# Cross-attention on one core: two V projections and two slices of Wo move from the prologue into empty steps of the first iteration

## The chip, the cores and the metric

The kernel runs on one core of a Trainium2 chip. The metric is the device time of one execution, in microseconds. Engines are called by their short names: PE is TensorE, ACT ScalarE, DVE VectorE, POOL GpSimd, and SP the SyncE whose queue issues the DMAs.

## What is computed

One cross-attention layer with a residual and a layer norm, for 8 batches of 224 query rows `x` and 750 context rows, width 512, 16 heads of 32, all in float32:

```python
q = (queries @ Wq.T + bq)   # (B, 224, 512), split into 16 heads
k = (keys @ Wk.T + bk)      # keys = values = ctx, (B, 750, 512)
v = (values @ Wv.T + bv)
att = softmax(q @ k.T / sqrt(32))
out = (att @ v) @ Wo.T + bo
out = queries + out
out = (out - mean) / sqrt(var + 1e-05) * gamma + beta
```

## The kernel before

**Tiling.** A batch is worked off in an iteration of 32 steps, that is 4 units (groups of 4 heads) of 8 steps. In a step PE computes the scores of the next step's head and query half (L523, `scores`), of which DVE takes the row maxima (L793, `row_max`). One unit later PE computes the scores again with the keys on the partitions, in twelve pieces (L547), and ACT takes the exponentials (L690). Two units later comes the visit: in the second step of a unit PE multiplies the exponentials with V (L563) and with a column of ones (L589, on sums that POOL makes), into a bank of PSUM. The PSUM bank that the visit uses is one of the two task banks.

**Tasks.** Each other step holds one task on PE: a transpose of a block of tokens (`ctxT`, `xT`), a projection of 12 matmuls (`K`, `Q`, `V`), or an output projection (`O`). The tables `OWN` (this batch), `NEXT` (the next batch) and `OUTPUT` (the batch before) give the task of each step by hand. In iteration 0 there is no batch before and no visit in the first two units, so its steps 1, 9, 18 and 21 hold neither task nor visit. A task writes the bank `s % 2` of `ps_task`; in the step behind it, it is saved. Transposes, K, Q and slices of W are split into two fp16 parts: ACT writes the high part (`high_part`), then DVE the low part (`save_task`). V is copied by DVE alone (L760), ahead of that step's row maximum; the other saves stand behind it. PE starts a task only when the task two steps before it, which used the same bank, is saved (L640, semaphore `task_saved`).

**Prologue.** Ahead of iteration 0 a list of 35 tasks (L91) transposes the weights ("W", a slice of 128 rows each) and computes what iteration 0 needs first. Its tasks go round six PSUM banks, four of which are those of the scores; the first scores wait until the last prologue task in one of these four is saved (L608). The weights land in `w_in`, a view of the memory of `probsT`, which the exponentials overwrite from iteration 0's second unit on. `y` holds the three biases for a while (`bias_rows`) and from iteration 1 on the output.

**SP's queue.** SP issues all DMAs in program order: the loads, then, once Q 0 is saved, the stacks of unit 0 (`fill_stack`, 4 parts for each of 4 heads, copies of `parts`, which the scores read), the tokens of batch 1, the rows, and after Q 1 the stacks of unit 1. With batch 0 the stacks of units 2 and 3 follow.

Of the kernel before, what the change touches and what calls it, by code (L numbers as in the profile page):

```python
# [12 lines left out]
DMA = 16  # L13


def build(nc, x, ctx_tokens, Wq, bq, Wk, bk, Wv, bv, Wo, bo, gamma, beta, out):
    B, NQ, D = x.shape
# [3 lines left out]
    P = 128  # L21
    DT = D // P
# [19 lines left out]
    PIECES_IN = ((0, 0), (0, 0), (1, 0), (2, 0), (2, 0), (2, 1), (1, 0), (2, 1),  # L42
                 (0, 0), (0, 0), (1, 0), (2, 1), (1, 0), (2, 1), (1, 0), (2, 1),
                 (0, 0), (0, 0), (2, 0), (2, 1), (1, 0), (2, 0), (2, 1), (1, 0)) + EVEN[3 * UNIT:]
    WARM_UP = 8
    KEEP_UP = 4
    MAX_SCALE = 1024.0
# [16 lines left out]
            16: ("ctxT", 4), 19: ("K", 1, 0), 20: ("ctxT", 5), 22: ("V", 1), 23: ("xT", 1), 24: ("K", 0, 1), 26: ("Q", 0),  # L64
            27: ("V", 2), 28: ("Q", 1), 29: ("K", 1, 1), 30: ("K", 2, 0), 31: ("K", 3, 0)}
    OUTPUT = {18: ("O", 0), 21: ("O", 1)}
    TASK_BANKS = 2
    VISIT_BANK = VISIT % TASK_BANKS
    EARLY_V = [t[1] for t in NEXT.values() if t[0] == "V"]
# [18 lines left out]
    assert UNIT + LOW_STEP < O_STEPS[0] and O_STEPS[1] < 2 * UNIT + HIGH_STEP  # L88
    STEP_OF = {t: s for s, t in {**OWN, **NEXT, **OUTPUT}.items()}
    SPLIT_KINDS = ("ctxT", "xT", "K", "Q", "W")  # L90
    prologue = [("W", "k", 0)] + [("ctxT", i) for i in range(3)] + [("xT", 0), ("xT", 1), ("W", "k", 1), ("W", "k", 2), ("K", 0, 0),  # L91
# [4 lines left out]
    PRO = len(prologue)  # L96
    PRO_BIASES = prologue.index(("K", 0, 0))

# [9 lines left out]
    def tasks_of(b):  # L108

        known = isinstance(b, int)  # L110
        found = dict(OWN) if not known or b < B else {}
        found.update(NEXT if not known or b < LAST else {})
        found.update(OUTPUT if not known or b > 0 else {})
        return found

    def is_last(u):
# [26 lines left out]
    def tasks_before(b):  # L143

        if isinstance(b, int):
            return PRO + sum(len(tasks_of(i)) for i in range(b))
        return PRO - len(OUTPUT) + (len(OWN) + len(NEXT) + len(OUTPUT)) * b

    def splits_before(b):
        return len([t for t in prologue if t[0] in SPLIT_KINDS]) + len([t for t in {**OWN, **NEXT}.values() if t[0] in SPLIT_KINDS]) * b  # L150

    def inputs_of(t):

# [10 lines left out]
    def saved_by(b, step):  # L164

        found = sorted(tasks_of(b))
        if step < 0:
            return -1 if step == -2 and not (isinstance(b, int) and b == 0) else 0
        return sum(s <= step for s in found)

    with ExitStack() as stack:
        def sb(name, shape, dt=F32):
            return stack.enter_context(nc.sbuf_tensor(name, shape, dt))
# [4 lines left out]
        def sem(name):  # L178
            return stack.enter_context(nc.semaphore(name))
# [32 lines left out]
        attn_parts = sb("attn_parts", [P, 2, UNITS, NQ], F16)  # L212
        resid = sb("resid", [P, 2, D])
        y = sb("y", [P, 2, D])
        stats = sb("stats", [P, 2, 6])
        mean_var = sb("mean_var", [P, 2, 2])
        var_eps = sb("var_eps", [P, 2])
# [6 lines left out]
        ident = sb("ident", [P, P])  # L224
# [1 line left out]


        ctx_loaded, x_loaded = [sem(f"ctx_loaded{i}") for i in range(2)], sem("x_loaded")
        w_loaded = {w: [sem(f"w{w}{f}_loaded") for f in range(DT if w == "k" else 1)] for w in "qkvo"}
        bias_loaded, rows_loaded, bias_turned = sem("bias_loaded"), sem("rows_loaded"), sem("bias_turned")  # L230
        resid_loaded = sem("resid_loaded")
        stacked = [[sem(f"stacked{g}_{h}") for h in range(HG)] for g in range(UNITS)]
# [124 lines left out]
        def _(sp):  # L357
            def load_ctx(b, half):
                tokens = dram(ctx_tokens, b).rearrange("(k p) d -> p k d", p=KP)
                tiles = slice(KT // 2 * half, KT // 2 * half + KT // 2)  # L360
                for part in CTX_PARTS:
                    sp.dma_start(ctx_in[part, tiles], tokens[part, tiles]).then_inc(ctx_loaded[half], DMA)
# [7 lines left out]
            def fill_stack(g):  # L370

                for h in range(HG):
                    rows_of_h = slice(DK * h, DK * h + DK)
                    for r, (q_part, k_part) in enumerate(SPLIT_ROWS):
                        to = slice(DK * r, DK * r + DK)
                        if q_part != k_part:
                            sp.dma_start(stacks[to, g, h, :], parts[rows_of_h, g, k_part, :]).then_inc(stacked[g][h], DMA)
                        else:
                            sp.dma_start(stacks[to, g, h, Kc], parts[rows_of_h, g, k_part, Kc]).then_inc(stacked[g][h], DMA)
                            sp.dma_start(stacks[to, g, h, Qc], parts[rows_of_h, g, 1 - q_part, Qc]).then_inc(stacked[g][h], DMA)  # L380
# [2 lines left out]
                sp.dma_start(dram(out, b).rearrange("(q p) d -> p q d", p=QP)[:, q], y[0:QP, q]).then_inc(stored, DMA)  # L383

            def load_w(w, W):
                sp.dma_start(w_in[:, "qkvo".index(w)], W.rearrange("(t p) d -> p t d", p=P)).then_inc(w_loaded[w][0], DMA)

            def load_wk_rows(f):
                sp.dma_start(w_in[:, "qkvo".index("k"), f], Wk[P * f:P * f + P]).then_inc(w_loaded["k"][f], DMA)

            load_wk_rows(0)
            load_ctx(0, 0)
# [5 lines left out]
            load_ctx(0, 1)  # L398
            load_w("q", Wq)
            load_w("v", Wv)  # L400
            load_w("o", Wo)
            sp.wait_ge(task_saved, prologue.index(("Q", 0)) + 1)
            fill_stack(0)
            for half in range(2):
                load_ctx(1, half)
            load_x(1)
            for name, v in (("gamma", gamma), ("beta", beta), ("bo", bo)):
                sp.dma_start(rows[name][0:QP], v.partition_broadcast(QP)).then_inc(rows_loaded, DMA)
# [57 lines left out]
        def _(pe):  # L466
# [12 lines left out]
            def task(t, n, bank, batch):  # L479

                kind = t[0]
                if kind == "ctxT":
                    pe.wait_ge(ctx_loaded[t[1] // (KT // 2)], DMA * len(CTX_PARTS) * (batch + 1))
                    for k in range(DT):
                        last = nc.tensor.transpose(bank[:, KP * k:KP * k + KP], ctx_in[0:KP, t[1], P * k:P * k + P], ident[0:KP, 0:KP])  # L485
                elif kind == "xT":
                    pe.wait_ge(x_loaded, DMA * (batch + 1))
                    for k in range(DT):
                        last = nc.tensor.transpose(bank[:, QP * k:QP * k + QP], x_in[0:QP, t[1], P * k:P * k + P], ident[0:QP, 0:QP])
                elif kind == "W":  # L490
                    if t[1] == "k" or t[2] == 0:
                        pe.wait_ge(w_loaded[t[1]][t[2]], DMA)
                    for k in range(DT):
                        last = nc.tensor.transpose(bank[:, P * k:P * k + P], w_in[:, "qkvo".index(t[1]), t[2], P * k:P * k + P], ident[:])
                elif kind == "O":
                    last = project_output(t[1], bank, range(UNITS), batch)
                else:

                    first, n_mm = True, 3 * DT
                    for k in range(DT):  # L500
                        for a, c in ((0, 0), (0, 1), (1, 0)):
                            if kind == "K":
                                g, half = t[1], t[2]
                                dst, lhsT, rhs = bank[:, 0:KH], wT["k"][:, a, k, P * g:P * g + P], ctxT[:, c, k, KH * half:KH * half + KH]
                            elif kind == "Q":
                                g = t[1]
                                dst, lhsT, rhs = bank[:, 0:NQ], wT["q"][:, a, k, P * g:P * g + P], xT[:, c, k, :]
                            else:
                                i = t[1]
                                dst, lhsT, rhs = bank[0:KP, :], ctxT[:, a, k, KP * i:KP * i + KP], wT["v"][:, c, k, :]  # L510
                            n_mm -= 1
                            last = nc.tensor.matmul(dst, lhsT, rhs, start=first, stop=(n_mm == 0))  # L512
                            first = False
                last.then_inc(task_ready, 1)
# [98 lines left out]
            def iteration(b, parity):  # L613
                tasks = iteration_tasks(b)
                before = tasks_before(b)
                for s in range(STEPS):
# [20 lines left out]
                    if s in tasks:  # L637
                        t, place, _ = tasks[s]

                        pe.wait_ge(task_saved, before + max([saved_by(b, s - TASK_BANKS) if not (isinstance(b, int) and b == B) else 0] + [tasks[STEP_OF[i]][1] + 1 for i in inputs_of(t)]))  # L640
                        visited = visit_before(b, s)
                        if visited is not None:
                            pe.wait_ge(attn_copied, visited + 1)
                        if isinstance(b, int) and b == B:
                            project_output(t[1], task_bank(b, s), [UNITS - 1], b - 1).then_inc(task_ready, 1)
                        else:
                            task(t, before + place, task_bank(b, s), batch_of(t, s, b))
# [330 lines left out]
```

## Time and profile before

| | us |
|---|---|
| runs (3) | 669.41, 670.51, 670.66; median 670.51 |
| the profiled execution | 670.35 |
| its span, first to last instruction | 668.5 |
| PE busy | 644.6 (96%) |
| DVE, ACT, POOL busy | 480.5, 334.2, 456.0 |

The span of the profile is 1.85 us shorter than the time of the same execution; times in the rows below are from the span's start. The prologue ends at about 39 us, iteration 0 at about 110. In the timeline, a row is a run of equal instructions on an engine: start, duration, engine, line, what it writes and reads, the count, and in brackets the idle time ahead of it with the instruction that ended the wait.

### The profile page before, as it was taken

To read this page: it belongs to the slowest core of one execution; us is meant where nothing else is said; L and a number is where in the kernel's file an instruction comes from. 1 tells how busy PE (TensorE), PEld (TensorE's weight loads), DVE (VectorE), ACT (ScalarE), POOL (GpSimd) and SP (SyncE) were. 2 spreads that over 40 slices of the span, in tenths; PEclk is the share of its full clock that TensorE was granted. 3 is DMA by queue.
4 is the path that set the end of the run, shared out by engine and by line. 5 is a ranking of instruction groups with operands and counts; after the bars stand their busy time and mean duration, and the time that the engine had idled before them with its cause. 6 is when DMAs were issued, how large, how long until landed. Compare 5 with 4: busy or idle time off the path is not lost.

```text
span 668.5 us, 15116 instructions
## 1 busy us (share of the span) xinstructions
PE 644.6 (96%) x5441; PEld 450.0 (67%) x5441; DVE 480.5 (72%) x680; ACT 334.2 (50%) x657; POOL 456.0 (68%) x458
## 2 busy tenths in 40 slices
PE   9999999999999999999999999999999999999893
PEld 8766676766777666776767667776677667665452
DVE  4676667778777686776767787776877777677775
ACT  4423645555455455554455554554555544555460
POOL 9302765876957688576858769576885868678942
PEclk9999999999999999999999999999999999999888
DMA  9383322231232223332133312322233201331010
GB/s 289 120 219 87 91 67 72 60 90 50 76 99 70 66 74 83 88 73 86 52 82 90 91 50 76 100 66 70 74 85 90 63 2 28 83 90 39 15 43 28
DMA packets 39562, 53.08 MB, mean 79 GB/s; under 512 B 13436, under 2 KB 25736, under 8 KB 39496
## 3 DMA queue, kind: packets, MB, share of 16 engines
q1 hardware_dynamic: 39496, 52.16, 29.2%
q8 instruction: 46, 0.75, 0.5%
q14 instruction: 20, 0.16, 0.1%
HBM read 24.52 MB, written 3.67 MB: 42 GB/s over the span
## 4 chain that ended last, share of the span: by engine, by line
PE 76%; POOL 12%; DVE 5%; issue 4%; ACT 2%; POOLq 0%; ACTq 0%; DVEq 0%
PE ps_task L512 34%; PE ps_scores L523 9%; PE ps_task L563 9%; PE ps_scoresT L547 8%; POOL pair_sums L902 6%; PE ps_task L475 6%; POOL head_sums L907 3%; POOL head_sums L910 2%; PE ps_scores L512 2%; PE ps_task L589 2%; ACT probsT L690 2%; DVE top L793 2%; PE ps_task L485 1%; DVE y L767 1%; DVE parts L755 1%
## 5 line engine op out<-in xcount | busy, mean ns | idle before, releaser
L793 DVE TENSOR_REDUCE top<-ps_scores 112x1 f32<-112x750 f32 x256 | 235.8, 928 | 115.6 <-PE ps_scores L523 114.5
L902 POOL TENSOR_TENSOR pair_sums<-probsT 125x672 f32<-125x672 f32 x122 | 199.1, 1632 | 163.5 <-ACT probsT L690 160.1
L690 ACT ACTIVATE probsT<-ps_scoresT 125x448 f32<-125x448 f32 x384 | 193.0, 545 | 156.8 <-PE ps_scoresT L547 153.9
L523 PE MATMUL ps_scores<-stacks 96*112 96x512 f16 (+1 forms) x512 | 126.6, 329 | 5.3 <-DVE top L793 4.1
L512 PE MATMUL ps_task<-wvT,ctxT 128*125 128x512 f16 x564 | 129.9, 380 | 0.8 <-DVE ctxT L757 0.7
L512 PE MATMUL ps_task<-ctxT,wkT 128*128 128x375 f16 x708 | 122.7, 323 | 0.1
L547 PE MATMUL ps_scoresT<-stacks 100*125 100x224 f16 x768 | 120.9, 264 | 2.0 <-ACT probsT L690 0.2
L547 PEld LDWEIGHTS ps_scoresT<-stacks 100*125 100x125 f16 x768 | 87.8, 138 | 35.0 <-ACT probsT L690 10.8
L512 PEld LDWEIGHTS ps_task<-wvT,ctxT 128*125 128x125 f16 x564 | 74.6, 136 | 40.0 <-DVE ctxT L757 0.9
L512 PEld LDWEIGHTS ps_task<-ctxT,wkT 128*128 128x128 f16 x708 | 68.7, 97 | 37.5 <-DVE v L760 0.5
L907 POOL TENSOR_TENSOR head_sums<-pair_sums 125x224 f32<-125x224 f32 x122 | 85.2, 698 | 10.4
L910 POOL TENSOR_TENSOR head_sums<-head_sums,pair_sums 125x224 f32<-125x224 f32 x122 | 80.9, 663 | 9.6
L563 PE MATMUL ps_task<-probsT,v 125*32 125x224 f32 x1488 | 81.3, 360 | 0.4 <-ACT attn_sums L698 0.4
L523 PEld LDWEIGHTS ps_scores<-stacks 96*112 96x112 f16 x512 | 59.2, 131 | 29.5 <-issue 18.3
L760 DVE COPY v<-ps_task 125x512 f32<-125x512 f32 x47 | 32.5, 692 | 43.1 <-PE ps_task L512 43.1
L563 PEld LDWEIGHTS ps_task<-probsT,v 125*32 125x32 f32 x1488 | 44.0, 110 | 27.9 <-issue 9.0
L672 ACT ACTIVATE parts<-ps_task,bk 128x375 f16<-128x375 f32 x59 | 33.8, 574 | 49.8 <-PE ps_task L512 49.8
L800 DVE RECIPROCAL recip<-attn_sums 128x112 f32<-128x112 f32 x64 | 53.5, 840 | 3.2 <-ACT attn_sums L698 3.2
L698 ACT COPY attn_sums<-ps_task 128x448 f32<-128x448 f32 x31 | 16.5, 533 | 71.7 <-PE ps_task L589 71.3
L475 PE MATMUL ps_task<-woT,attn_parts 128*112 128x512 f16 x192 | 44.3, 381 | 0.3
L512 PE MATMUL ps_task<-xT,wqT 128*128 128x224 f16 x360 | 39.4, 259 | 0.0
L755 DVE SCALAR_TENSOR_TENSOR parts<-ps_task,bk,parts 128x375 f16<-128x375 f32 x59 | 35.2, 597 | 1.0 <-ACT parts L672 1.0
(94 smaller groups left out, 592.0 us busy)
## 6 DMA issues: line engine op xcount, KB each, us to landing
stacks<-parts SPq DMA_DIRECT2D x256, 60.9 KB, 2.0
ctx_in<-in_ctx SPq DMA_DIRECT2D x16, 672.0 KB
stacks<-parts SPq DMA_DIRECT2D x128, 46.9 KB, 2.0
x_in<-in_x SPq DMA_DIRECT2D x8, 448.0 KB, 3.7
resid<-in_x SPq DMA_DIRECT2D x8, 448.0 KB, 3.8
out_y<-y SPq DMA_DIRECT2D x16, 224.0 KB, 2.3
stacks<-parts SPq DMA_DIRECT2D x128, 14.0 KB, 1.8
ctx_in<-in_ctx SPq DMA_DIRECT2D x16, 78.0 KB
```

Source lines behind the costliest of these rows:

```text
L475: last = nc.tensor.matmul(bank[0:QP, :], attn_parts[:, a, k, QP * q:QP * q + QP], wT["o"][:, c, k, :], start=(k == 0 and (a, c) == (0, 0)) ...
L512: last = nc.tensor.matmul(dst, lhsT, rhs, start=first, stop=(n_mm == 0))
L523: last = nc.tensor.matmul(ps_scores[0:QP, s % RING, keys], stacks[0:STACK_ROWS, g, h, NK + QP * q:NK + QP * q + QP], stacks[0:STACK_ROWS, ...
L547: last = nc.tensor.matmul(ps_scoresT[0:KP, piece % 2, NQ * i:NQ * i + NQ], stacks[:, g, h, KP * k:KP * k + KP], stacks[:, g, h, Qc], start ...
L563: last = nc.tensor.matmul(ps_attn[c:c + DK, 0:NQ], v[of_batch][0:KP, k, P * g + c:P * g + c + DK], probsT[0:KP, g % 2, h, k, :], start=(k ...
L690: nc.scalar.activation(probsT[0:KP, g % 2, h, 2 * j:2 * j + 2, :].rearrange("p k q -> p (k q)"), ps_scoresT[0:KP, piece % 2, 0:2 * NQ], AC ...
L755: nc.vector.scalar_tensor_tensor(dst, src, b16, high, ALU.add, ALU.subtract).then_inc(task_saved, 1)
L793: nc.vector.tensor_reduce(top[0:QP, g % 2, HG * q + h:HG * q + h + 1], ps_scores[0:QP, s % RING, 0:NK], AX.X, ALU.max).then_inc(top_ready, 1)
L800: nc.vector.reciprocal(recip[:, cols], attn_sums[:, 1, cols]).then_inc(recip_ready, 1)
L902: nc.gpsimd.tensor_tensor(pair_sums[0:KP], probsT[0:KP, g % 2, h, 0:3, :], probsT[0:KP, g % 2, h, 3:6, :], ALU.add).then_inc(pair_sums_rea ...
L907: nc.gpsimd.tensor_tensor(head_sums[0:KP, g % 2, h, :], pair_sums[0:KP, 0], pair_sums[0:KP, 1], ALU.add).then_inc(two_sums_ready, 1)
L910: nc.gpsimd.tensor_tensor(head_sums[0:KP, g % 2, h, :], head_sums[0:KP, g % 2, h, :], pair_sums[0:KP, 2], ALU.add).then_inc(head_sums_read ...
```

## The change

The last four tasks of the prologue's list go: Wo slice 2, V 1, Wo slice 3 and V 2. They become the table `FIRST`, which fills the steps 1, 9, 18 and 21 of iteration 0. Since the steps 18 and 21 come when `probsT` is already written with exponentials, the lower half of Wo is loaded into `y`, once the biases there have been turned. The first half of the tokens of batch 1 is loaded ahead of the stacks of unit 0. The iterations from 1 on hold the same instructions as before.

```diff
+    FIRST = {1: ("V", 1), 9: ("V", 2), 18: ("W", "o", 2), 21: ("W", "o", 3)}
...
-                ("W", "v", 2), ("W", "v", 3), ("K", 3, 0), ("W", "o", 0), ("V", 0), ("W", "o", 1), ("W", "o", 2), ("V", 1),
-                ("W", "o", 3), ("V", 2)]
+                ("W", "v", 1), ("Q", 1), ("W", "v", 2), ("W", "v", 3), ("K", 3, 0), ("W", "o", 0), ("V", 0), ("W", "o", 1)]
...
-        found.update(OUTPUT if not known or b > 0 else {})
+        found.update(OUTPUT if not known or b > 0 else FIRST)
...
+        wo_in = (w_in[:, 3, 0:WO_HALF], y[:])
...
-            load_w("o", Wo)
+            load_wo_half(0)
+            sp.wait_ge(bias_turned, 1)
+            load_wo_half(1)
             sp.wait_ge(task_saved, prologue.index(("Q", 0)) + 1)
+            load_ctx(1, 0)
             fill_stack(0)
-            for half in range(2):
-                load_ctx(1, half)
+            load_ctx(1, 1)
             load_x(1)
...
-                    if t[1] == "k" or t[2] == 0:
+                    if t[1] == "o":
+                        pe.wait_ge(wo_loaded[t[2] // WO_HALF], DMA)
+                    elif t[1] == "k" or t[2] == 0:
                         pe.wait_ge(w_loaded[t[1]][t[2]], DMA)
...
-                        pe.wait_ge(task_saved, before + max([saved_by(b, s - TASK_BANKS) if not (isinstance(b, int) and b == B) else 0] + [tasks[STEP_OF[i]][1] + 1 for i in inputs_of(t)]))
+                        pe.wait_ge(task_saved, before + max([saved_by(b, s - TASK_BANKS) if not (isinstance(b, int) and b == B) else 0] + [tasks[STEP_OF[i]][1] + 1 for i in (inputs_of(t) if s in NEXT else [])]))
```

The seam between prologue and iteration 0 on PE, before. `ident,probsT` is a slice of W (`probsT` holds `w_in`), `wvT,ctxT` a V, `ctxT,wkT` a K, `stacks` the scores (two matmuls for one step):

```order
L494 MATMUL ps_task<-ident,probsT 128x128 x4
L512 MATMUL ps_task<-wvT,ctxT 125x512 x12
L494 MATMUL ps_scores<-ident,probsT 128x128 x8
L512 MATMUL ps_scores<-wvT,ctxT 125x512 x12
L494 MATMUL ps_scores<-ident,probsT 128x128 x4
L512 MATMUL ps_task<-wvT,ctxT 125x512 x12
L523 MATMUL ps_scores<-stacks 112x512
L523 MATMUL ps_scores<-stacks 112x238
L523 MATMUL ps_scores<-stacks 112x512
L523 MATMUL ps_scores<-stacks 112x238
L512 MATMUL ps_task<-ctxT,wkT 128x375 x12
```

The same place on PE in the changed kernel, from Wo slice 0 to the task of step 1:

```order
L507 MATMUL ps_task<-ident,probsT 128x128 x4
L525 MATMUL ps_task<-wvT,ctxT 125x512 x12
L507 MATMUL ps_scores<-ident,probsT 128x128 x4
L536 MATMUL ps_scores<-stacks 112x512
L536 MATMUL ps_scores<-stacks 112x238
L536 MATMUL ps_scores<-stacks 112x512
L536 MATMUL ps_scores<-stacks 112x238
L525 MATMUL ps_task<-ctxT,wkT 128x375 x12
L536 MATMUL ps_scores<-stacks 112x512
L536 MATMUL ps_scores<-stacks 112x238
L525 MATMUL ps_task<-wvT,ctxT 125x512 x12
```

The first scores now follow a slice of W that lies in a bank of the scores, and a V stands in step 1, behind K 2 and one pair of scores.

PE in steps 18 and 19 of iteration 0, before, from the sums of the visit to the task of step 19 (L547 are pieces):

```order
L589 MATMUL ps_task<-head_sums,ones 32x224 x4
L523 MATMUL ps_scores<-stacks 112x512
L523 MATMUL ps_scores<-stacks 112x238
L547 MATMUL ps_scoresT<-stacks 125x224 x4
L523 MATMUL ps_scores<-stacks 112x512
L523 MATMUL ps_scores<-stacks 112x238
L547 MATMUL ps_scoresT<-stacks 125x224 x4
L512 MATMUL ps_task<-ctxT,wkT 128x375 x12
```

and in the changed kernel:

```order
L602 MATMUL ps_task<-head_sums,ones 32x224 x4
L536 MATMUL ps_scores<-stacks 112x512
L536 MATMUL ps_scores<-stacks 112x238
L560 MATMUL ps_scoresT<-stacks 125x224 x4
L507 MATMUL ps_task<-ident,y 128x128 x4
L536 MATMUL ps_scores<-stacks 112x512
L536 MATMUL ps_scores<-stacks 112x238
L560 MATMUL ps_scoresT<-stacks 125x224 x4
L525 MATMUL ps_task<-ctxT,wkT 128x375 x12
```

The slice of Wo, read from `y`, stands between the pieces of step 18 and the scores of step 19. In step 21 the other slice stands at the same place.

SP's queue behind the loads of Wq and Wv in the changed kernel, up to the first head's stack of unit 0:

```order
L394 DMA probsT<-in_L_xattn_Wo 128x2x512
L394 DMA y<-in_L_xattn_Wo 128x2x512
L366 DMA ctx_in<-in_ctx 112x3x512
L366 DMA ctx_in<-in_ctx 13x3x512
L383 DMA stacks<-parts 32x750
L384 DMA stacks<-parts 32x224
L381 DMA stacks<-parts 32x974 x2
```

Before, one load of Wo (`128x4x512`) stood there with the stacks right behind it; the two token loads came after the fourth head's stack, with the other half's.

## Rows read from the trace of the kernel before

**Rows 1.** The page, busy time, share of the span and instructions of each engine.

```profile
PE 644.6 (96%) x5441; PEld 450.0 (67%) x5441; DVE 480.5 (72%) x680; ACT 334.2 (50%) x657; POOL 456.0 (68%) x458
```

**Rows 2.** PE's timeline, end of the prologue: start, duration, engine, line, instruction, count.

```profile
32.76 1.04 PE L494 MATMUL ps_scores<-ident,probsT 128*128 128x128 f32 x8
33.63 2.75 PE L512 MATMUL ps_scores<-wvT,ctxT 128*125 128x512 f16 x12
36.22 0.60 PE L494 MATMUL ps_scores<-ident,probsT 128*128 128x128 f32 x4
36.66 2.75 PE L512 MATMUL ps_task<-wvT,ctxT 128*125 128x512 f16 x12
39.24 0.80 PE L523 MATMUL ps_scores<-stacks 96*112 96x512 f16 x4
40.20 2.09 PE L512 MATMUL ps_task<-ctxT,wkT 128*128 128x375 f16 x12
```

**Rows 3.** Timelines of ACT and DVE, saves of the last prologue tasks.

```profile
36.85 0.60 ACT L674 ACTIVATE woT<-ps_scores 128x512 f16<-128x512 f32 x1 [2.38 <-PE ps_scores L494]
...
37.49 0.69 DVE L753 SCALAR_TENSOR_TENSOR woT<-ps_scores,woT 128x512 f16<-128x512 f32 x1 [0.38 <-ACT woT L674]
39.45 0.69 DVE L760 COPY v<-ps_task 125x512 f32<-125x512 f32 x1 [1.27 <-PE ps_task L512]
```

**Rows 4.** PE's timeline, iteration 0: step 2's task, scores of unit 1, step 10's task.

```profile
44.16 0.65 PE L485 MATMUL ps_task<-ident,ctx_in 125*128 125x125 f32 x4 [1.23 <-DVE parts L755]
...
52.31 0.48 PE L523 MATMUL ps_scores<-stacks 96*112 96x512 f16 x2
...
58.77 0.65 PE L485 MATMUL ps_task<-ident,ctx_in 125*128 125x125 f32 x4 [0.88 <-DVE parts L755]
```

**Rows 5.** Timeline of all engines in steps 18 to 22 (PEld loads PE's weights).

```profile
76.57 0.48 PE L523 MATMUL ps_scores<-stacks 96*112 96x512 f16 x2
...
77.17 0.84 PE L547 MATMUL ps_scoresT<-stacks 100*125 100x224 f16 x4
77.60 0.19 PEld L547 LDWEIGHTS ps_scoresT<-stacks 100*125 100x125 f16 x2 [0.24 <-ACT probsT L690]
...
81.33 0.60 DVE L755 SCALAR_TENSOR_TENSOR parts<-ps_task,bk,parts 128x375 f16<-128x375 f32 x1
...
84.12 1.08 PE L512 MATMUL ps_task<-wvT,ctxT 128*125 128x512 f16 x4 [0.72 <-DVE ctxT L757]
```

**Rows 6.** SP's timeline, DMA issues.

```profile
6.97 1.40 SPq L386 DMA_DIRECT2D probsT<-in_L_xattn_Wo  x1
23.29 0.61 SPq L379 DMA_DIRECT2D stacks<-parts  x1
...
24.57 1.23 SPq L377 DMA_DIRECT2D stacks<-parts  x2
...
34.52 1.98 SPq L362 DMA_DIRECT2D ctx_in<-in_ctx  x4
...
39.62 1.22 SPq L377 DMA_DIRECT2D stacks<-parts  x2
...
71.82 10.08 SPq L362 DMA_DIRECT2D ctx_in<-in_ctx  x4
```

**Rows 7.** DMA issues 25.8 to 28.3, then 38.4 to 40.85: KB each, us to landing.

```profile
stacks<-parts SPq DMA_DIRECT2D x3, 60.9 KB, 2.0
...
stacks<-parts SPq DMA_DIRECT2D x1, 46.9 KB, 8.7
```

**Rows 8.** Stretches: busy time of PE, PEld, DVE, ACT, POOL, granted clock, DMA share, GB/s.

```profile
42.20:44.20 2.00, 0.77 (x6) 0.34 (x4) 1.55 (x3) 0.57 (x1) 0.00 (x0) 1.00 1.03 257
...
628.00:630.00 2.00, 1.05 (x5) 0.88 (x6) 2.00 (x3) 0.00 (x0) 1.92 (x3) 0.66 0.04 8
630.00:632.00 2.00, 2.00 (x13) 0.81 (x12) 2.00 (x4) 0.98 (x2) 1.92 (x3) 0.50 0.00 0
...
638.00:640.00 2.00, 2.00 (x28) 0.88 (x24) 1.99 (x2) 1.33 (x4) 1.92 (x2) 0.78 0.72 222
```

**Rows 9.** PE's timeline near the end, behind its longest stop.

```profile
628.95 0.84 PE L523 MATMUL ps_scores<-stacks 96*112 96x512 f16 x2 [2.47 <-DVE top L793]
```

More of the change, by code:

```diff
@@ L44, in build @@
                  (0, 0), (0, 0), (2, 0), (2, 1), (1, 0), (2, 0), (2, 1), (1, 0)) + EVEN[3 * UNIT:]
+    WO_HALF = DT // 2
     WARM_UP = 8
@@ L90, in build @@
     SPLIT_KINDS = ("ctxT", "xT", "K", "Q", "W")
-    prologue = [("W", "k", 0)] + [("ctxT", i) for i in range(3)] + [("xT", 0), ("xT", 1), ("W", "k", 1), ("W", "k", 2), ("K", 0, 0),
[4 rows of a table removed]
+    prologue = [("W", "k", 0), ("ctxT", 0), ("ctxT", 1), ("ctxT", 2), ("xT", 0), ("xT", 1), ("W", "k", 1), ("W", "k", 2),
[3 rows of a table added]
     PRO = len(prologue)
@@ L146, in tasks_before @@
             return PRO + sum(len(tasks_of(i)) for i in range(b))
-        return PRO - len(OUTPUT) + (len(OWN) + len(NEXT) + len(OUTPUT)) * b
+        return PRO + len(FIRST) - len(OUTPUT) + (len(OWN) + len(NEXT) + len(OUTPUT)) * b
     def splits_before(b):
-        return len([t for t in prologue if t[0] in SPLIT_KINDS]) + len([t for t in {**OWN, **NEXT}.values() if t[0] in SPLIT_KINDS]) * b
+        found = prologue + ([] if isinstance(b, int) and b == 0 else list(FIRST.values()))
+        return len([t for t in found if t[0] in SPLIT_KINDS]) + len([t for t in {**OWN, **NEXT}.values() if t[0] in SPLIT_KINDS]) * b
     def inputs_of(t):
@@ L228, in build @@
         ctx_loaded, x_loaded = [sem(f"ctx_loaded{i}") for i in range(2)], sem("x_loaded")
-        w_loaded = {w: [sem(f"w{w}{f}_loaded") for f in range(DT if w == "k" else 1)] for w in "qkvo"}
+        w_loaded = {w: [sem(f"w{w}{f}_loaded") for f in range(DT if w == "k" else 1)] for w in "qkv"}
+        wo_loaded = [sem(f"wo{i}_loaded") for i in range(2)]
         bias_loaded, rows_loaded, bias_turned = sem("bias_loaded"), sem("rows_loaded"), sem("bias_turned")
@@ L385, in load_w, with load_wo_half @@
             def load_w(w, W):
-                sp.dma_start(w_in[:, "qkvo".index(w)], W.rearrange("(t p) d -> p t d", p=P)).then_inc(w_loaded[w][0], DMA)
+                sp.dma_start(w_in[:, "qkv".index(w)], W.rearrange("(t p) d -> p t d", p=P)).then_inc(w_loaded[w][0], DMA)
+            def load_wo_half(half):
+                rows_in = Wo[P * WO_HALF * half:P * WO_HALF * (half + 1)].rearrange("(t p) d -> p t d", p=P)
+                sp.dma_start(wo_in[half], rows_in).then_inc(wo_loaded[half], DMA)
             def load_wk_rows(f):
-                sp.dma_start(w_in[:, "qkvo".index("k"), f], Wk[P * f:P * f + P]).then_inc(w_loaded["k"][f], DMA)
+                sp.dma_start(w_in[:, "qkv".index("k"), f], Wk[P * f:P * f + P]).then_inc(w_loaded["k"][f], DMA)
             load_wk_rows(0)
@@ L490, in task @@
                 elif kind == "W":
-                    if t[1] == "k" or t[2] == 0:
+                    if t[1] == "o":
+                        pe.wait_ge(wo_loaded[t[2] // WO_HALF], DMA)
+                    elif t[1] == "k" or t[2] == 0:
                         pe.wait_ge(w_loaded[t[1]][t[2]], DMA)
+                    rows_in = wo_in[t[2] // WO_HALF][:, t[2] % WO_HALF] if t[1] == "o" else w_in[:, "qkv".index(t[1]), t[2]]
                     for k in range(DT):
-                        last = nc.tensor.transpose(bank[:, P * k:P * k + P], w_in[:, "qkvo".index(t[1]), t[2], P * k:P * k + P], ident[:])
+                        last = nc.tensor.transpose(bank[:, P * k:P * k + P], rows_in[:, P * k:P * k + P], ident[:])
                 elif kind == "O":
```

4 rows, old and new, of the table prologue are left out of this document.

## The prediction

> **What bounds the kernel now.** Read the page's busy line first: TensorE (PE) is busy 96% of the span and no other engine over 72% [rows 1]. The chain that ended last says the same, so the time is about PE's own work plus the places where PE stands still, and a change that adds and removes no PE work can gain only at such places. The second view is therefore PE's timeline around the seam that the change touches, with the bracket that tells what PE waited for. The prologue runs PE without a gap [rows 2]. Behind it, in iteration 0, PE stops 1.23 us ahead of the task of step 2 and 0.88 us ahead of that of step 10, both times for VectorE (DVE) to save the task before it [rows 4]; a few shorter stops lie in steps 18 to 22 [rows 5]. These are the steps next to the empty slots 1, 9, 18 and 21.
>
> One reading aid: a matmul's shown end lies 0.17 us behind the moment at which the next may be issued (V 2 is issued at 36.66 and ends at 39.41, the next matmul starts at 39.24 [rows 2]). I count by issue times, so a stop is 0.17 us wider than its bracket: 1.40 and 1.05 us.
>
> **The change part by part.** The amount of PE, ScalarE (ACT) and DVE work stays; only places change. I follow the start of one instruction after the other.
>
> (a) Out of the prologue. V 1 takes 2.59 us (33.63 to 36.22), V 2 2.58 (36.66 to 39.24), Wo slice 3 0.44 (36.22 to 36.66), Wo slice 2 half of the 0.87 of its pair (32.76 to 33.63), 0.43 [rows 2]. Sum 6.04 us: PE has issued all of the shorter prologue at 33.20 in place of 39.24.
>
> (b) A new wait. The prologue now ends in Wo slice 1, whose bank is one of the four that the scores use, so the first scores wait until it is saved. A W slice is saved in two steps, ACT then DVE. The nearest rows are those of Wo slice 3: PE has issued it at 36.66, ACT works from 36.85, DVE from 37.49 for 0.69, to 38.18 [rows 3], and a release takes 0.04 more, as from that save of V 2 that ended at 40.14 to PE at about 40.20. That is 1.56 us. Below, the bound is the save of V 2, DVE alone: PE went on 0.96 us behind it (39.24 to 40.20) [rows 2, 3]. Above, a DVE that is still copying V 0 adds its 0.69: 2.25. I take 1.56, as it is the same operation, and V 0's copy starts more than half a microsecond before the slice leaves ACT. First scores at 34.76: 4.48 us early. Behind this wait stands all of PE's queue.
>
> (c) An old wait goes. K 2 of step 0 waited for the save of V 2, 0.96 us behind the first scores [rows 2]; the two pairs of scores alone need 0.66. Gain 0.30: 4.78 us early.
>
> (d) V 1 in step 1 costs 2.58 and stands where PE waited 1.40: 1.18 us are given back. 3.60 early at step 2.
>
> (e) V 2 in step 9: 2.58 against 1.05 hidden, 1.53 given back. 2.07 early at step 10.
>
> What could be late next there is DVE: each copy of V (0.69 [rows 3]) comes ahead of a row maximum. I take nothing for it, because that maximum is wanted only two scores later, behind a whole K or V task; the bound is 0.69 for both together.
>
> (f) Wo slices 2 and 3 in steps 18 and 21, 0.44 us of PE each. In step 19 the second pair of pieces waits for ACT until 77.60 whatever PE does; PE has the scores before it done by 76.90 [rows 5], so 0.44 more only moves the first pair from 77.17 to 77.34. In step 21 the slice may start when K 1's save ends at 81.93 (81.33 + 0.60); behind it V 1 of the next batch waits for DVE until 84.12, with 0.72 us of idle PE [rows 5]. So I put both at nothing; if the cover fails they cost 0.87. Their saves add 0.60 us to ACT and 0.69 to DVE in steps 19 and 22 [rows 3]; they are queued behind the pieces or maxima that PE waits for first.
>
> (g) SP's queue. The wait for the turned biases stands where SP had nothing to issue from 8.37 to 23.29 [rows 6], and nothing stands between it and that later wait but half of Wo. The first half of the next tokens now goes ahead of the stacks of unit 0, 2 of the 4 issues that took 1.98 us: 0.99 us later for these stacks, and all behind them as before. Landing is bounded by 2.0 us, the usual, and 8.7, behind a full queue [rows 7]. The last part of the first stack was issued at about 25.2, so now at 26.2, and lands at 28.2 to 34.9, against 34.76: cost 0 to 0.1. For unit 1 the last part is issued at 40.2 as before and landed at 48.9; its scores, at 52.31 [rows 4], move to 48.7. Cost 0 to 0.2, and the queue there is shorter by half a batch of tokens (768,000 bytes by the shapes), so I take 0 twice.
>
> Sum: −6.04 + 1.56 − 0.30 + 1.18 + 1.53 = −2.07 us. The profiled execution took 670.35, so 668.28; the median of the three runs is 0.16 higher, so I forecast **668.4**. Nothing later in the program is tied to an absolute time: SP, which issues at its own pace up to there, waits for PE from 71.82 on (10.08 us for four issues that else take 1.98 [rows 6]), so the whole rest should slide. With the bounds, best 1.56 to 0.96: 667.8; worst +0.69, +0.87 and +0.3: 670.3.
>
> **A place where the clock decides.** PE's granted clock is 1.00 (2.4 GHz) through the 1.23 us stop at 42.9, but after the 2.47 us stop that ended at 628.95 it fell to 0.50 (1.2 GHz) until about 639 [rows 8, 9]. The new wait is 1.56 by issue, 1.39 in the bracket's measure, so far nearer to the stop that cost nothing.
> The Trainium skill (TensorE: Matmul & The Clock Gate, What's actually happening) says that half rate is the default and that only activity keeps the full rate, a rule that speaks against a change which opens a new hole in a gapless stretch. By the row the sum stays at 668.4; by that rule at its worst the time is the first rival's.
>
> **The rivals.**
> 1. Slower: the new wait at 33.2 costs the clock. The stretch in which it was low near the end took away (1 − 0.66)·2 + 4·0.50·2 + (1 − 0.78)·2 = 5.1 us of full-rate time (six rows of 2 us, 628 to 640) [rows 8]. After the seam PE is just as much the bound, so 668.4 + 5.1 = 673.5. It decides from 4.1 us at half rate on (2.07 doubled). For it: the stop is longer than that of 1.23. Against it: PE is gapless for the 30 us before it. 7%.
> 2. The cover fails: the W slices are not hidden and the V copies push a maximum: 668.4 + 0.87 + 0.69 = 670.0. For it: DVE is on the chain at 84.12. 10%.
> 3. The transfers: stacks land at the late bounds, 668.4 + 0.3 = 668.7. For it: landing of 8.7. 8%.
> 4. It doesn't do what it says: the head start is used up by something that keeps its own pace (SP, POOL), and the end stays at 670.5. For it: up to 71.82 SP issues without regard to PE. Against it: its transfers land ahead of their use by the margins in (g), and from 71.82 it follows PE [rows 6]. 8%.
> 5. The fall of the clock near the end depends on when the stop comes; shifted by 2 us it could stay away: 668.4 − 5.1 = 663.3. Against it: the runs before lie within 1.25 us, so none of them differed by that much. 5%.
>
> **How the numbers follow.** The forecast gets the remaining 62%. A measurement of this kernel can tell about 0.2% (1.3 us) from no change, so faster means below 669.2. Faster: the forecast but for a little (0.60), rivals 3 and 5 (0.13), a sliver of rival 2 (0.02): 0.75. Slower: rival 1 and a little: 0.08. The rest, 0.17, is the same. The range 667.4 to 670.5 takes in the bounds of (b), (e), (f), (g) and rivals 2 to 4, and leaves out rivals 1 and 5 and a few per cent.
>
> **What would show it.** In the changed profile: first scores at about 34.8 with PE idle some 1.4 us before them, released by DVE's save of woT; V tasks straight behind the scores in steps 1 and 9; no idle PE ahead of the tasks of steps 2 and 10; steps 18 to 22 as long as before; the last task of iteration 0 two microseconds earlier than before, and this distance kept to the end. The forecast is wrong if the first scores wait for stacks, if PE's clock falls at 33, if new waits on DVE come up in steps 3 to 12, or if the distance shrinks later.

## The result and the profile after

The changed kernel took 668.16 us (median of 22 runs, 665.29 to 671.03) against 671.26 us before (22 runs, 667.98 to 676.68). The ratio is 0.9952 with a 95% interval of 0.9934 to 0.9969: faster by 0.3 to 0.7%. The forecast was 668.4 us and a gain of 2.07 us, a ratio of 0.9969, which lies at the edge of that interval. The profiled execution took 668.14 us with a span of 666.2, 2.3 us shorter than the span before.

The busy line of the page, which answers to [rows 1]. PE does the same work in a shorter span:

```profile
PE 643.4 (97%) x5441; PEld 450.2 (68%) x5441; DVE 480.2 (72%) x680; ACT 333.6 (50%) x657; POOL 455.9 (68%) x458
```

PE's timeline of the changed kernel, from Wo slice 0 to the task of step 2 (V 0 between the slices is left out), and the task of step 10 (start, duration, engine, line, instruction, count, idle time ahead). It answers to [rows 2] and [rows 4]:

```profile
29.84 0.60 PE L507 MATMUL ps_task<-ident,probsT 128*128 128x128 f32 x4
...
32.87 0.60 PE L507 MATMUL ps_scores<-ident,probsT 128*128 128x128 f32 x4
34.88 0.84 PE L536 MATMUL ps_scores<-stacks 96*112 96x512 f16 x4 [1.41 <-DVE woT L766]
35.56 2.08 PE L525 MATMUL ps_task<-ctxT,wkT 128*128 128x375 f16 x12
37.48 0.48 PE L536 MATMUL ps_scores<-stacks 96*112 96x512 f16 x2
37.81 2.75 PE L525 MATMUL ps_task<-wvT,ctxT 128*125 128x512 f16 x12
...
40.72 0.59 PE L495 MATMUL ps_task<-ident,ctx_in 125*128 125x125 f32 x4
...
56.83 0.59 PE L495 MATMUL ps_task<-ident,ctx_in 125*128 125x125 f32 x4
```

The brackets ahead of the tasks of steps 2 and 10 are gone (1.23 and 0.88 us before); in their place stands one of 1.41 us ahead of the first scores, and DVE's save of `woT` ends it. The saves themselves, ACT first, then DVE, answer to [rows 3]:

```profile
33.51 0.60 ACT L687 ACTIVATE woT<-ps_scores 128x512 f16<-128x512 f32 x1 [2.40 <-PE ps_scores L507]
...
34.14 0.69 DVE L766 SCALAR_TENSOR_TENSOR woT<-ps_scores,woT 128x512 f16<-128x512 f32 x1 [0.37 <-ACT woT L687]
```

PE's timeline in steps 18 to 22, which answers to [rows 5]. The two slices of Wo (reading `y`) stand there, and V 1 of the next batch still waits for DVE. The last row is that of the longest stop near the end and answers to [rows 9]:

```profile
74.58 0.60 PE L507 MATMUL ps_task<-ident,y 128*128 128x128 f32 x4
...
80.00 0.66 PE L507 MATMUL ps_task<-ident,y 128*128 128x128 f32 x4
...
82.13 2.80 PE L525 MATMUL ps_task<-wvT,ctxT 128*125 128x512 f16 x12 [0.71 <-DVE ctxT L770]
...
626.96 0.84 PE L536 MATMUL ps_scores<-stacks 96*112 96x512 f16 x2 [2.47 <-DVE top L806]
```

The gain must be read without what came before Wo slice 0 in either execution, since that slice starts at 29.84 here and in the kernel before at 29.73 (the same idle matmuls early in the prologue took 1.85 us in one and 1.74 in the other):

```profile
29.73 0.60 PE L494 MATMUL ps_task<-ident,probsT 128*128 128x128 f32 x4
```

So the yardstick below is the distance on PE from the start of Wo slice 0 to that of V 1 of the next batch: 84.12 − 29.73 = **54.39 us before, 82.13 − 29.84 = 52.29 us after, a gain of 2.10 us**. It is kept: the scores behind the longest stop near the end, at 628.95 before [rows 9], start at 626.96, 1.99 us earlier, which with the 0.11 us of the start is 2.10 again.

### The profile page after: what moved, and what is told of

Same layout as the page of the kernel before. It is cut to its first block, busy times and chain, and to the rows that moved or that the text cites. A ratio compares the mean times of both kernels' runs of the same rounds, so it can differ in the third digit from the quotient of the medians.

```text
span 666.2 us, 15118 instructions
## 1 busy us (share of the span) xinstructions
PE 643.4 (97%) x5441; PEld 450.2 (68%) x5441; DVE 480.2 (72%) x680; ACT 333.6 (50%) x657; POOL 455.9 (68%) x458
## 4 chain that ended last, share of the span: by engine, by line
PE 76%; POOL 12%; DVE 5%; issue 4%; ACT 2%; POOLq 0%; ACTq 0%; DVEq 0%
PE ps_task L525 35%; PE ps_scores L536 10%; PE ps_task L576 9%; PE ps_scoresT L560 8%; POOL pair_sums L915 6%; PE ps_task L485 6%; POOL head_sums L920 3%; POOL head_sums L923 3%; PE ps_task L602 2%; PE ps_scores L525 2%; ACT probsT L703 2%; DVE top L806 1%; PE ps_task L495 1%; DVE y L780 1%; PE ps_scores L588 1%
## 5 line engine op out<-in xcount | busy, mean ns | idle before, releaser
L525 PE MATMUL ps_task<-wvT,ctxT 128*125 128x512 f16 x576 | 132.7, 380 | 0.8 <-DVE ctxT L770 0.7
L525 PEld LDWEIGHTS ps_task<-wvT,ctxT 128*125 128x125 f16 x576 | 76.2, 136 | 41.0 <-DVE ctxT L770 0.9
```

## The experiments

**V 0 last, no save to wait for** (label e_rot). The prologue's last two tasks change places, and the banks go round so that the last two lie in the task banks (ACT's and DVE's saves take the same index, in two lines more):

```diff
-                ... ("K", 3, 0), ("W", "o", 0), ("V", 0), ("W", "o", 1)]
+                ... ("K", 3, 0), ("W", "o", 0), ("W", "o", 1), ("V", 0)]
...
-                task(t, n, pro_banks[n % PRO_BANKS], 0)
+                task(t, n, pro_banks[(n - PRO) % PRO_BANKS], 0)
...
-            pe.wait_ge(task_saved, max(n for n in range(PRO) if n % PRO_BANKS < len(score_banks)) + 1)
+            pe.wait_ge(task_saved, max(n for n in range(PRO) if (n - PRO) % PRO_BANKS < len(score_banks)) + 1)
```

> Edit to the changed kernel: V 0 becomes the last task of the prologue, behind Wo slice 1, and the six banks go round so that the last two tasks lie in the task banks, so the first scores wait for no save. Measure: distance on TensorE from the start of Wo slice 0 to the start of V 1 of the next batch in step 22: 54.39 us before (29.73 to 84.12), 52.29 in the changed kernel (29.84 to 82.13). Theory (the seam costs 1.41 us of idle, and nothing hides it): first scores right behind V 0, K 2 0.96 us later, distance 52.29 - 1.30 = 51.0, time about 1.3 us below the changed kernel's, ratio to before about 0.994. Rival (the seam's idle time only takes the place of a later wait, for VectorE or for stacks): the distance stays at 52.3 and a new wait shows behind step 2.

PE's timeline of this kernel; Wo slice 0 started at 29.76:

```profile
29.76 0.60 PE L507 MATMUL ps_scores<-ident,probsT 128*128 128x128 f32 x4
30.19 0.60 PE L507 MATMUL ps_task<-ident,probsT 128*128 128x128 f32 x4
30.63 2.75 PE L525 MATMUL ps_task<-wvT,ctxT 128*125 128x512 f16 x12
33.22 0.80 PE L536 MATMUL ps_scores<-stacks 96*112 96x512 f16 x4
34.17 2.09 PE L525 MATMUL ps_task<-ctxT,wkT 128*128 128x375 f16 x12
...
80.75 2.80 PE L525 MATMUL ps_task<-wvT,ctxT 128*125 128x512 f16 x12 [0.71 <-DVE ctxT L770]
```

The first scores follow V 0 with no stop, K 2 starts 0.95 us behind them, and the distance is 80.75 − 29.76 = 50.99 us, 1.30 less than in the changed kernel. No new wait stands in the stretch. So the stop at the seam was pure cost. The time was 666.94 us (12 runs), a ratio of 0.9942 (0.9922 to 0.9962) to before; the times alone can't tell 1.3 us from the changed kernel, the distance can.

**The slices of Wo alone** (label e_w).

```diff
-    FIRST = {1: ("V", 1), 9: ("V", 2), 18: ("W", "o", 2), 21: ("W", "o", 3)}
+    FIRST = {18: ("W", "o", 2), 21: ("W", "o", 3)}
...
-                ... ("W", "o", 0), ("V", 0), ("W", "o", 1)]
+                ... ("W", "o", 0), ("V", 0), ("W", "o", 1), ("V", 1), ("V", 2)]
```

(with the banks of the experiment above, so that V 2 lies in a task bank)

> The slices of Wo alone move to steps 18 and 21; V 1 and V 2 stay at the end of the prologue, the last one in a task bank as before. Theory (the slices are hidden behind waits of steps 19 and 22): distance 54.39 - 0.87 = 53.5 us. Rival (the cover fails): 54.4, as before.

PE's timeline, Wo slice 0, the two stops that are back, and the end of the yardstick:

```profile
31.71 0.60 PE L507 MATMUL ps_scores<-ident,probsT 128*128 128x128 f32 x4
...
45.27 0.65 PE L495 MATMUL ps_task<-ident,ctx_in 125*128 125x125 f32 x4 [1.23 <-DVE parts L768]
...
59.87 0.65 PE L495 MATMUL ps_task<-ident,ctx_in 125*128 125x125 f32 x4 [0.88 <-DVE parts L768]
...
85.23 1.08 PE L525 MATMUL ps_task<-wvT,ctxT 128*125 128x512 f16 x4 [0.71 <-DVE ctxT L770]
```

85.23 − 31.71 = 53.52 us, 0.87 below before: the slices are hidden to the last hundredth. (Here slice 0 started about two microseconds later than elsewhere: ahead of it PE waited 0.84 us for the first tokens, 0.31 us for the first query rows and 0.62 us for a part of Wk to land. The distance is free of that.)

**The V tasks alone** (label e_v).

```diff
-    FIRST = {1: ("V", 1), 9: ("V", 2), 18: ("W", "o", 2), 21: ("W", "o", 3)}
+    FIRST = {1: ("V", 1), 9: ("V", 2)}
...
-                ... ("W", "o", 0), ("V", 0), ("W", "o", 1)]
+                ... ("W", "o", 0), ("V", 0), ("W", "o", 1), ("W", "o", 2), ("W", "o", 3)]
```

> V 1 and V 2 alone move to steps 1 and 9; the slices of Wo stay, and the prologue ends with Wo slice 3 in a bank of the scores. Theory: 54.39 - 5.17 (two V) + 1.56 (first scores wait for the slice's save) - 0.30 (K 2 no longer waits) + 1.18 + 1.53 (what the two V give back in steps 1 and 9) = 53.2 us. Rival (the copies of V push row maxima and open a wait): up to 53.9.

PE's timeline at Wo slice 0, at the seam and at the end of the yardstick:

```profile
29.10 0.60 PE L507 MATMUL ps_task<-ident,probsT 128*128 128x128 f32 x4
...
35.34 0.84 PE L536 MATMUL ps_scores<-stacks 96*112 96x512 f16 x4 [1.73 <-DVE woT L766]
...
82.59 2.80 PE L525 MATMUL ps_task<-wvT,ctxT 128*125 128x512 f16 x12 [0.71 <-DVE ctxT L770]
```

82.59 − 29.10 = 53.49 us, a gain of 0.90 where 1.2 was expected; that lies in the rival's range too, but the rows behind the seam rule the rival out. From K 2 to the task of step 2, to that of step 10 and to V 1 of the next batch it is 5.16, 16.10 and 25.31 us, in the changed kernel 5.16, 16.11 and 25.30. What differs is the stop at the seam, 1.73 against 1.41 us, for here three slices of W stand in a row at the end, and DVE saves them more slowly than PE makes them:

```profile
33.40 1.89 DVE L766 SCALAR_TENSOR_TENSOR woT<-ps_scores,woT 128x512 f16<-128x512 f32 x3 [0.37 <-ACT woT L687]
```

That is 0.63 us a slice against 0.44 on PE. The parts add up: 0.87 + 0.90 + the 0.32 by which this stop is longer give 2.09, against 2.10 for the whole change.

**The order of SP's queue undone** (label e_ctx).

```diff
-            load_ctx(1, 0)
             fill_stack(0)
+            load_ctx(1, 0)
             load_ctx(1, 1)
```

> The order of the queue is undone: the first half of batch 1's tokens is loaded behind the stacks of unit 0 again, all else as in the changed kernel. Theory (the transfers had slack): tokens issued at about 34 us are there by 40.7, when step 2 wants them, and the first stack of unit 1 lands at 48.6 to 48.9 against 48.8, so the distance is 52.3 to 52.6 us. Rival (the moved load is what makes the rest possible): TensorE waits for the tokens at 40.7 by 1 to 4 us, distance 53.3 to 56.

PE's timeline at Wo slice 0, the task of step 2, the scores of unit 1, and the end of the yardstick:

```profile
29.63 0.60 PE L507 MATMUL ps_task<-ident,probsT 128*128 128x128 f32 x4
...
40.51 0.61 PE L495 MATMUL ps_task<-ident,ctx_in 125*128 125x125 f32 x4
...
49.21 0.53 PE L536 MATMUL ps_scores<-stacks 96*112 96x512 f16 x2 [0.41 <-DMA stacks<-parts]
...
82.56 2.80 PE L525 MATMUL ps_task<-wvT,ctxT 128*125 128x512 f16 x12 [0.71 <-DVE ctxT L770]
```

The tokens were there when step 2 wanted them, but the stacks of unit 1 were not: PE waited 0.41 us for them (0.58 by issue time), and the distance is 82.56 − 29.63 = 52.93 us, 0.64 more than in the changed kernel and 0.3 more than the theory's upper end. All 0.64 lie between the tasks of steps 2 and 10. So the moved load does pay, through the stacks behind it in the queue and not through the tokens. DMA issues of the stack that these scores read first (KB each, us to landing): its first part and its last two in the changed kernel (views of 36.5 to 38.4 and of 38.4 to 40.85), then its last two in this kernel (38.4 to 40.85). Before, the first part took 8.7 [rows 7] and the last two 8.2:

```profile
stacks<-parts SPq DMA_DIRECT2D x1, 46.9 KB, 7.0
...
stacks<-parts SPq DMA_DIRECT2D x2, 60.9 KB, 6.3
...
stacks<-parts SPq DMA_DIRECT2D x2, 60.9 KB, 8.9
```

This execution also shows how little one span says: its distance is longer than the changed kernel's, and yet its span was 664.6 us against 666.2. The clock explains it: from the scores behind the longest stop to the end of the span it is 36.9 us here and 39.2 in the changed kernel. Stretches of 2 us near the end of this kernel (busy time of PE, PEld, DVE, ACT, POOL, granted clock, DMA share, GB/s):

```profile
628.00:630.00 2.00, 2.00 (x16) 0.92 (x15) 2.00 (x4) 0.98 (x2) 1.92 (x2) 0.60 0.04 8
630.00:632.00 2.00, 2.00 (x15) 1.02 (x14) 1.77 (x3) 1.30 (x3) 2.00 (x2) 0.55 0.30 87
632.00:634.00 2.00, 2.00 (x20) 1.25 (x19) 1.56 (x2) 1.04 (x4) 1.92 (x3) 1.00 0.08 28
```

and the same place in the changed kernel, which answers to [rows 8]:

```profile
624.00:626.00 2.00, 0.49 (x8) 0.06 (x8) 1.85 (x2) 0.80 (x2) 1.92 (x3) 0.86 0.00 0
626.00:628.00 2.00, 1.04 (x5) 0.86 (x6) 2.00 (x3) 0.00 (x0) 1.92 (x3) 0.50 0.03 8
...
634.00:636.00 2.00, 2.00 (x14) 1.22 (x14) 1.29 (x2) 0.52 (x2) 1.64 (x4) 0.58 0.19 58
636.00:638.00 2.00, 2.00 (x29) 0.95 (x22) 1.99 (x2) 1.56 (x5) 1.92 (x2) 1.00 0.67 224
```

After the same stop of PE the clock was below 1.00 in two rows of one execution and in six of the other. That led to the next three runs, which take the fall away.

**The kernel before, with idle matmuls in the long stop** (label b_keep).

```diff
+                    if isinstance(b, int) and b == LAST and s == 27:
+                        pe.wait_ge(task_saved, before + tasks[O_STEPS[1]][1] + 1)
+                        for _ in range(11):
+                            nc.tensor.matmul(ps_task[:, 1 - VISIT_BANK, 0:P], ident[:], ident[:], start=True, stop=True)
                     if has_step(b, s + 1):
                         scores((s + 1) % STEPS, b if s < STEPS - 1 else b + 1)
```

> The kernel before with 11 idle matmuls of the identity, into a task bank that is free there, in the 2.47 us stop of TensorE near the end (step 27 of the last full iteration); their result is not used. Theory (the stop brings the clock down, and how long it stays down differs from run to run and makes most of the spread): the clock stays at 1.00 there, the time falls by 2 to 5 us, and the runs lie closer together. Rival (the clock falls for another reason, or the stretch isn't bound by TensorE): no change, or slower by the matmuls' 2.3 us.

666.79 us (9 runs, 666.26 to 671.54) against 671.47 before in the same session, a ratio of 0.994 (0.9919 to 0.9962). The clock stayed at 1.00 through the place in its profile. Seven of the nine runs lie within 1.6 us, but 668.98 and 671.54 do not, with mean clocks of 0.996 and 0.994, so not all of the scatter is this clock. The whole spread, 5.3 us, is no smaller than the 4.6 us of the 14 runs before, so that part of the expectation is not borne out. PE's timeline, Wo slice 0 and the end of the yardstick:

```profile
30.04 0.60 PE L494 MATMUL ps_task<-ident,probsT 128*128 128x128 f32 x4
...
84.44 1.94 PE L512 MATMUL ps_task<-wvT,ctxT 128*125 128x512 f16 x8 [0.72 <-DVE ctxT L761]
```

**The changed kernel with the same idle matmuls** (label e_keep; the same edit).

> The changed kernel with the same 11 idle matmuls. Theory: the difference of this run and the kernel before with the idle matmuls is the change's own gain without the clock's scatter: 2.1 us, as the traces say. Rival (the change gains more than its seam, for instance since its shift alters the clock near the end): 3 us or more in this comparison too, or 1 us or less.

664.83 us (6 runs), a ratio of 0.9906 (0.9886 to 0.9927). Against 666.79 for the kernel before with the same edit, the change alone is worth 1.96 us here. With six and nine runs, spread over 3.2 and 5.3 us, these medians alone don't settle it against the rival's 1 or 3 us. The distances do for the stretch that they span: 84.44 − 30.04 = 54.40 us in that kernel and 82.82 − 30.53 = 52.29 here, as in the two kernels without the idle matmuls (54.39 and 52.29). PE's timeline (each idle matmul stands as two records) and the clock of the stretches at that place:

```profile
30.53 0.60 PE L507 MATMUL ps_task<-ident,probsT 128*128 128x128 f32 x4
...
82.82 2.80 PE L525 MATMUL ps_task<-wvT,ctxT 128*125 128x512 f16 x12 [0.72 <-DVE ctxT L774]
...
625.13 2.72 PE L634 MATMUL ps_task<-ident 128*128 128x128 f32 x22
627.71 0.50 PE L536 MATMUL ps_scores<-stacks 96*112 96x512 f16 x2
```

```profile
626.00:628.00 2.00, 2.00 (x19) 1.89 (x18) 2.00 (x3) 0.00 (x0) 1.84 (x4) 1.00 0.00 0
628.00:630.00 2.00, 1.94 (x20) 1.15 (x18) 2.00 (x4) 1.05 (x3) 1.92 (x2) 1.00 0.03 8
```

**Both together** (label e_best: V 0 last, and the idle matmuls).

> Both: V 0 last in the prologue with no save to wait for, and the idle matmuls near the end. Theory: 1.3 us below the changed kernel with idle matmuls, and 5 to 8 us below the kernel before (ratio 0.988 to 0.993).

663.30 us (5 runs, 662.40 to 664.07), a ratio of 0.9879 (0.9862 to 0.9897): 8.2 us below the kernel before, a little beyond the 5 to 8 that were expected, and 1.53 us below the changed kernel with idle matmuls. The distance is 80.00 − 29.01 = 50.99 us, as in e_rot:

```profile
29.01 0.60 PE L507 MATMUL ps_scores<-ident,probsT 128*128 128x128 f32 x4
...
80.00 2.80 PE L525 MATMUL ps_task<-wvT,ctxT 128*125 128x512 f16 x12 [0.72 <-DVE ctxT L774]
```

This version beats both kernels of the study.

**The stop at the seam made longer** (label e_long).

```diff
+                if n == PRO - 1:
+                    for i in range(2):
+                        nc.vector.reciprocal(recip[:, QP * i:QP * i + QP], w_in[:, 1, 0, 0:QP])
                 save_task(t, n, splits, pro_banks[n % PRO_BANKS], 0, 0)
```

> The changed kernel with the seam's stop made longer: VectorE computes two reciprocals of 0.84 us, which nothing reads, ahead of the save of Wo slice 1, so that TensorE's stop before the first scores grows from 1.41 to about 2.7 us, a little above the 2.47 us after which the clock fell near the end. Theory (the clock doesn't fall at the seam): distance from Wo slice 0 to V 1 of the next batch 52.3 + 1.25 = 53.5 us, clock 1.00 from 36 us on. Rival (a stop of this length brings the clock down here too): the clock falls to 0.50 behind the stop, distance 55 to 59 us.

The stop grew to 2.36 us only, since DVE's instructions overlap: the first reciprocal starts at 34.01, before V 0's copy ends at 34.09, and the save at 35.48, 1.47 us later, where two of 0.84 make 1.68. PE's timeline at Wo slice 0, the seam and the end of the yardstick, then the stretches around the seam:

```profile
30.18 0.60 PE L507 MATMUL ps_task<-ident,probsT 128*128 128x128 f32 x4
...
36.17 0.84 PE L536 MATMUL ps_scores<-stacks 96*112 96x512 f16 x4 [2.36 <-DVE woT L766]
...
83.41 2.80 PE L525 MATMUL ps_task<-wvT,ctxT 128*125 128x512 f16 x12 [0.72 <-DVE ctxT L770]
```

```profile
34.00:36.00 2.00, 0.00 (x0) 0.00 (x0) 2.00 (x4) 0.44 (x1) 0.00 (x0) 1.00 0.26 62
36.00:38.00 2.00, 1.83 (x12) 1.23 (x13) 1.31 (x3) 0.00 (x0) 0.00 (x0) 1.00 0.59 110
```

The distance is 83.41 − 30.18 = 53.23 us, 0.94 more than in the changed kernel, which is the 0.95 by which the stop is longer. The clock stayed at 1.00. It is one execution, and the stop is 0.11 us shorter than that of 2.47 near the end, so it speaks for a margin above the changed kernel's 1.41 us and does not show where the limit is. (Behind the long stop near the end, 2.46 us in this execution, the clock fell here too.)

## Why the prediction was right, point by point

- **(a) and (b), the seam.** The new wait was forecast at 1.56 us by issue time and is 34.88 − 33.31 = 1.57 (slice 1 issued at 32.87 + 0.44). (The prediction's 0.04 for a release is 0.06 by the rows that it names, which would have made 1.58.) The cause is the one named, the two-step save of a W slice that lies in a bank of the scores; e_rot shows it by taking it away, e_long by stretching it.
- **(c)** K 2 stands 0.68 us behind the first scores, not 0.96: 0.28 gained, 0.30 forecast.
- **(d) and (e), the V tasks.** From K 2 to the task of step 2 it is 5.16 us now and was 3.96: 1.20 given back, 1.18 forecast. From there to the task of step 10 it is 16.11 and was 14.61: 1.50, against 1.53. The copies of V moved no row maximum onto the chain.
- **(f), the slices of Wo.** From step 10 to V 1 of the next batch 25.30 us, before 25.35: at nothing, as forecast; e_w confirms it alone.
- **(g), the queue.** No wait for a stack in the changed kernel. That the late bound was real shows in e_ctx: with the queue in its old order the landing took 8.9 us and the cost was 0.64, where the text gave 0 to 0.2 for unit 1. So that bound was too low; the forecast took 0 for the shorter queue, and with it the stacks landed in 6.3 us.
- **The sum.** −2.07 forecast, −2.10 in the distance, −1.96 between the two kernels with idle matmuls. The comparison of the times says −3.1 (671.26 to 668.16), with an interval of about −2.1 to −4.4. That 668.16 came so close to 668.4 is partly luck: the forecast started from 670.51, and from the 671.26 of the 22 runs its −2.07 gives 669.2. The yardstick is the same to 0.01 us in two executions of each kernel, so the mechanism is worth 2.1 us up to V 1 of the next batch. The scatter of single runs goes largely with the clock: in the changed kernel the span is 663.1 to 663.4 us where the mean granted clock was 0.993 (five runs), and 667.3 and 667.5 where it was 0.984. But runs of the same clock (for the kernel before, those beside the experiments) still differ by more than 2.1 in the median span, by 2.4 us at 0.984 and 0.985 and by 2.8 at 0.988. No run shows where that excess lay.
- **The rivals.** Rival 1 (the clock falls at the seam) didn't come, and in e_long not at 2.36 us either. Rivals 2 and 4 fell with the distances. Rival 3 is true only with the queue in its old order. Rival 5 didn't come: the clock fell at the same stop near the end, in the row of 624 to 626 in place of 628 to 630.
- **What was off:** the price of the clock near the end. The prediction took the 5.1 us of one execution for a fixed price and argued in rival 5 that the runs "lie within 1.25 us, so none of them differed by that much". Those were three runs. Over 22 they lie within 8.7 us, and the low stretch is two rows long in one execution and six in another. The fall itself came in all seven profiles that have the stop unfilled; only its length varies. Nor do the 5.1 us reach the end in full: from the scores behind the 0.32 us stop ahead of it (625.04 before, 625.64 in b_keep) to the end of the span it is 43.5 us with the fall and 39.8 without, 3.7 us. The forecast didn't rest on it, but the range, 667.4 to 670.5, was drawn as if the scatter of single runs were small.

## What to carry to other kernels

Work moved from a saturated stretch into steps that stand still gains what they stood still, less the wait that its removal uncovers where it was: ask which instruction is now last in the old place, and what its save costs (here 1.57 us for a two-engine save in a bank that the next stage needs; reordering two tasks and turning the banks gave 1.3 of it back). Where single runs scatter by more than the gain, measure a distance between two fixed instructions in the traces, and take a large scatter apart before reading a difference of times.

## What the runs showed of the hardware that was not expected

In the seven executions that leave the long stop near the end unfilled (2.46 to 2.50 us, behind one of 0.32), TensorE's clock fell there to 1.2 GHz. It was below 2.4 GHz in two rows of 2 us up to six, though PE was busy all the time behind the stop. With idle matmuls in the stop (b_keep, e_keep, e_best) the granted clock stayed at 1.00. A stop of 2.36 us behind a gapless stretch did not bring the clock down, in one execution; whether its length or the gapless stretch ahead of it made the difference is not shown. Eleven matmuls that compute nothing of use took 4.7 us off the kernel before (671.47 to 666.79, with an interval of 2.6 to 5.4). The Trainium skill (TensorE: Matmul & The Clock Gate, What's actually happening) has the clock gated by how busy the engine has lately been; the fall at the stop, and its absence once matmuls fill it, agree with that (0.50 against 1.00).
